# One stage of a decoder layer: mixer projections from rounded parts, and its order of work changed

## The chip, the cores and the metric

The kernel runs on one core of one Trainium2 chip. The core has five engines with queues of their own: PE (TensorE, matrix products), DVE (VectorE), ACT (ScalarE), POOL (GpSimd) and SP (SyncE, which issues DMAs). They order their work among each other by semaphores. The metric is the time of one execution on the device in microseconds (us); three executions of the kernel before took 2155.66, 2158.6 and 2159.18 us, the median is 2158.6.

## The reference, cut to what matters

A layer of a decoder for 64 sequences of 128 tokens with 256 features. It has three blocks, each followed by a residual and a layer norm: a recurrent mixer, an attention over a context, and a mixture of experts with a shared expert. Only the mixer is touched:

```python
xn = _layernorm(x, ln_gamma, ln_beta)
k = einsum('btc,dc->btd', xn, Wk); v = einsum('btc,dc->btd', xn, Wv); r = einsum('btc,dc->btd', xn, Wr)
td, tf = sigmoid(time_decay), sigmoid(time_first)
kv = k * v
csum = cumsum(kv * power(td, t_idx), axis=1)          # along the 128 tokens
shifted = concatenate([zeros, csum[:, :-1]], axis=1)
wkv = tf * kv + td * shifted
out = einsum('btc,dc->btd', sigmoid(r) * wkv, Wo)
x = _layernorm(x + out)
```

All inputs and results are float32.

## The kernel before, in words

The kernel runs five stages one after the other, with a barrier between them: tables and constants, the mixer, attention, experts, and the last combination. All rows of x stay on the chip during the mixer. The mixer takes them in 16 groups of four sequences (512 rows); 128 tokens lie on the partitions, or, after a turn, 128 of the 256 features. For a group g the work is:

- `moments_in` (DVE, L428 and L432): mean and variance of each row; `rstd_in` (POOL, L377 to L382): four instructions on columns of four numbers, of which L380 is a power with exponent -0.5; `norm_in` (ACT, L320): the normed rows xn.
- `turn` (PE, L267): eight transposes into two banks; `turned` (ACT, L328): the copy out of the banks, with gamma and beta, into xnt, of which there is one buffer.
- `project` (PE, L281): for each half c of the features the products for keys, values and gates. Each is made of two float32 matmuls, which TensorE runs as two passes each, so four matmul instructions stand in the trace. `keys` (ACT, L335) copies the keys out of their bank, `gate` (ACT, L341) takes the sigmoid.
- `keyed` (DVE, L448): keys times values; `decayed` (POOL, L394): times the decay; `summed` (DVE): a scan (L454), and an instruction that adds the present token (L458); `gated` (POOL, L402): times the gates, into y, of which there is one buffer.
- `mix` (PE, L292): the output product in two halves; `residual` (DVE, L463); then `moments_out`, `rstd_out` and `norm_out` as for the first norm, on the result.

Each engine has its order written out by hand, in a function `period(g)` that holds one group's central work and the beginnings and ends of its neighbours; it is called for g = 0, 1, in a hardware loop over 2 to 14, and for 15. PE's order is: project half 0 of g, mix half 0 of g-1, project half 1 of g, turn g+1, mix half 1 of g-1. POOL's is: rstd_in of g+1, decayed half 0, rstd_out of g-2, decayed half 1, gated both halves; `gated` waits until `mix` of g-1 has read y. DVE's is: residual half 1 of g-2, moments_in of g+1, keyed half 0, moments_out of g-2, summed half 0, residual half 0 of g-1, keyed half 1, summed half 1. ACT's is: keys and gate of half 0, norm_in of g+1, keys of half 1, norm_out of g-2, gate of half 1, turned of g+1. SP loads x group by group, the mixer's four weights right after the first group, and then the weights of the attention stage.

A function used by other stages, `split_product` (L1505), makes a product from operands that are cut into a high part, rounded to the type float32r, and the low part that is left: three matmuls of one pass for each chunk of 128 (high times high, high times low, low times high).

## Time and profile before

| | |
|---|---|
| three executions, median | 2158.6 us |
| the profiled execution | 2157.45 us |
| its span from first to last instruction | 2155.7 us |
| mean granted TensorE clock over the span | 0.972 |
| busy shares PE, DVE, ACT, POOL | 93%, 70%, 58%, 69% |

Times in the trace are counted from the start of the span. The mixer's first projection starts at 25.75 us, its last norm ends at 274.01 us, so it is about an eighth of the span. "Idle before" and the name behind the arrow tell how long an engine stood still and what released it. A granted clock of 1.00 is 2.4 GHz, half of it 1.2 GHz.

### The profile page before, as it was taken

To read this page: it belongs to the slowest core of one execution; us is meant where nothing else is said; L and a number is where in the kernel's file an instruction comes from. 1 tells how busy PE (TensorE), PEld (TensorE's weight loads), DVE (VectorE), ACT (ScalarE), POOL (GpSimd) and SP (SyncE) were. 2 spreads that over 40 slices of the span, in tenths; PEclk is the share of its full clock that TensorE was granted. 3 is DMA by queue.
4 is the path that set the end of the run, shared out by engine and by line. 5 is a ranking of instruction groups with operands and counts; after the bars stand their busy time and mean duration, and the time that the engine had idled before them with its cause. 6 is when DMAs were issued, how large, how long until landed. Compare 5 with 4: busy or idle time off the path is not lost. (4 is left out here: it accounts for less than half of the span.)

```text
span 2155.7 us, 51639 instructions
## 1 busy us (share of the span) xinstructions
PE 2007.5 (93%) x14104; PEld 1747.0 (81%) x14104; DVE 1505.7 (70%) x3607; ACT 1255.8 (58%) x3472; POOL 1487.6 (69%) x1739
## 2 busy tenths in 40 slices
PE   5999859999999999975999999999999999579998
PEld 2555548888888788765999999999999999558886
DVE  3666636877878778764677778888888888335554
ACT  2555446665666666632677777777777777324443
POOL 2666521577776767674577778888888888459764
PEclk9999979999999999997999999999999999789999
DMA  4300013233242242322767777677777777366642
GB/s 130 98 0 0 0 44 128 80 109 128 78 146 89 78 156 78 98 70 65 232 227 241 233 233 229 230 235 236 233 233 234 234 234 234 122 228 234 197 167 98
DMA packets 244902, 329.87 MB, mean 153 GB/s; under 512 B 50074, under 2 KB 167234, under 8 KB 244836
## 3 DMA queue, kind: packets, MB, share of 16 engines
q1 hardware_dynamic: 218788, 279.97, 40.3%
q0 software_dynamic: 26048, 49.10, 6.2%
q8 instruction: 32, 0.52, 0.1%
q14 instruction: 34, 0.28, 0.0%
HBM read 236.17 MB, written 77.18 MB: 145 GB/s over the span
## 5 line engine op out<-in xcount | busy, mean ns | idle before, releaser
L1191 POOL DMA_INDIRECT slot_token<-a_entry,a_slot_i x256 | 263.2, 1028 | 112.1 <-issue 71.6
L1687 POOL DMA_INDIRECT part_rows<-e_out,e_dest x184 | 210.7, 1145 | 74.0 <-issue 66.0
L1820 ACT ACTIVATE e_sg<-e_g 128x256 f32<-128x256 f32 x368 | 141.8, 385 | 197.9 <-PE e_g L1512 197.5
L1679 POOL DMA_INDIRECT e_xg<-x_rows,e_tok x188 | 196.6, 1046 | 85.9 <-issue 56.2
L1869 DVE TENSOR_TENSOR e_h<-e_sg,e_u 128x256 f32<-128x256 f32 x368 | 157.9, 429 | 94.1 <-PE e_u L1512 40.4
L1011 ACT ACTIVATE a_prob<-a_s,a_ntop 128x128 f32<-128x128 f32 x512 | 180.9, 398 | 0.9 <-DVE a_ntop L1382 0.7
L1695 POOL TENSOR_TENSOR e_wd1l<-e_raw_d,e_wd1h 128x256 fp32r<-128x256 f32 x184 | 145.4, 826 | 18.2 <-ACT e_wd1h L1800 17.6
L1695 POOL TENSOR_TENSOR e_wd0l<-e_raw_d,e_wd0h 128x256 fp32r<-128x256 f32 x184 | 146.1, 830 | 14.2 <-ACT e_wd0h L1800 13.5
L1884 DVE TENSOR_SCALAR e_out<-e_d,e_dest 128x256 f32<-128x256 f32 x184 | 80.7, 480 | 95.6 <-PE e_d L1512 95.6
L1512 PE MATMUL e_d<-e_wd1h,e_ht1h 128*128 128x256 f32 x368 | 109.2, 297 | 24.5 <-issue 24.5
L866 PE MATMUL a_o<-a_wo,a_ot 128*128 128x256 f32 x512 | 123.2, 384 | 8.3 <-DVE a_ot L1449 8.3
L1011 ACT ACTIVATION_READ_ACCUMULATOR a_prob<-a_s,a_ntop 128x1 f32 x512 | 122.1, 238 | 0.0
L866 PEld LDWEIGHTS a_o<-a_wo,a_ot 128*128 128x128 f32 x512 | 93.4, 192 | 19.2 <-DVE a_ot L1449 8.9
L2127 ACT ACTIVATE f_sg<-f_g 128x512 f32<-128x512 f32 x52 | 31.1, 598 | 133.2 <-PE f_g L1512 133.2
L1512 PE MATMUL e_d<-e_wd0h,e_ht0h 128*128 128x256 f32 x368 | 108.0, 293 | 0.0
L1512 PE MATMUL e_g<-e_xth,e_wg1h 128*128 128x256 f32 x368 | 103.9, 282 | 2.2 <-DVE e_xtl L1855 2.2
L1512 PE MATMUL e_g<-e_xth,e_wg0h 128*128 128x256 f32 x368 | 104.3, 283 | 1.4 <-DVE e_xtl L1855 1.4
L1512 PE MATMUL e_d<-e_wd1l,e_ht1h 128*128 128x256 f32 x368 | 105.1, 286 | 0.0
L1512 PE MATMUL e_d<-e_wd1h,e_ht1l 128*128 128x256 f32 x368 | 105.1, 286 | 0.0
L1512 PE MATMUL e_d<-e_wd0l,e_ht0h 128*128 128x256 f32 x368 | 104.3, 283 | 0.0
L1512 PE MATMUL e_d<-e_wd0h,e_ht0l 128*128 128x256 f32 x368 | 104.1, 283 | 0.0
L1512 PE MATMUL e_u<-e_xth,e_wu1h 128*128 128x256 f32 x368 | 104.1, 283 | 0.0
(332 smaller groups left out, 7464.6 us busy)
## 6 DMA issues: line engine op xcount, KB each, us to landing
e_raw_g<-in_eg SPq DMA_DIRECT2D x94, 512.0 KB
e_raw_u<-in_eu SPq DMA_DIRECT2D x94, 512.0 KB, 5.5
e_raw_d<-in_ed SPq DMA_DIRECT2D x93, 512.0 KB
part_rows<-a_zero SPq DMA_DIRECT2D x16, 2048.0 KB
f_part<-part_rows SPq DMA_DIRECT2D x16, 2048.0 KB, 9.5
x<-in_x SPq DMA_DIRECT2D x16, 512.0 KB, 3.6
x_rows<-x SPq DMA_DIRECT2D x16, 512.0 KB
out_rows<-f_res SPq DMA_DIRECT2D x16, 512.0 KB, 9.9
```

The source lines that it names most:

```text
L866: last = pe.matmul(bank_o[:, 0:D], ot[:, m, :], wo[:, m, :], start=(m == 0), stop=(m == IC - 1))
L1011: last = act.activation(prob[b % 2][:, h, :], bank_s[r][:, m * T:(m + 1) * T], ACT.Exp, bias=ntop[b % 2][:, h:h + 1], accum_out=den[b % 2] ...
L1191: pool.indirect_dma_start(k.slot_tok, bass.IndirectOffsetOnAxis(ap=slot_i[:, j, q:q + 1], axis=0), entry[:, j, q, :], None, bounds_check=S ...
L1512: last = pe.matmul(out, a, b, start=(n == 0 and t == 0), stop=(n == len(chunks) - 1 and t == 2))
L1679: pool.indirect_dma_start(xg[a][:, n, :], None, k.x2_d, bass.IndirectOffsetOnAxis(ap=tok[a][:, n, 0:1], axis=0))\
L1687: pool.indirect_dma_start(k.part_d, bass.IndirectOffsetOnAxis(ap=dest[a][:, n, 1:2], axis=0), out[a][:, n, :], None).then_inc(put[a], 16)
L1695: pool.tensor_tensor(wd[par][1][:, m, :], raw_d[par][:, m, :], wd[par][0][:, m, :].bitcast(F32), ALU.subtract).then_inc(dl_rdy, 1)
L1820: act.activation(sg[m % 2][:], bank_g[m % 2][:, 0:SETW], ACT.Silu).then_inc(sg_rdy, 1)
L1869: dve.tensor_tensor(hid[m % 2], sg[m % 2][:], bank_u[m % 2][:, 0:SETW], ALU.mult)\
L1884: dve.tensor_scalar(out[a][:, n, :], bank_d[0:RT, (n % 2) * D:(n % 2 + 1) * D], gate[:, n, 2:3], None, ALU.mult).then_inc(out_rdy, 1)
L2127: act.activation(sg[m % 2][:], bank_g[m % 2][:], ACT.Silu).then_inc(sg_rdy, 1)
```

## The change

Five things are changed in the mixer; the other stages only slice a constant that has become twice as wide.

1. The three projections are made by `split_product`. Gamma is multiplied into the weights, whose high and low parts are cut once at the start (`weights_high` on ACT, `weights_low` on DVE); beta times the weights is a vector for each projection, computed once by PE (`offsets`) and added where keys, values and gates leave their banks. The turned rows are cut for every group: ACT copies the high part, DVE subtracts it from the bank (`turned_low`). xnt now has two buffers of two parts.
2. PE's order in a period is: project half 0 of g, turn g+1, project half 1 of g, and both halves of mix of g-1 at the end.
3. y has two buffers, so `gated` waits for `mix` of g-2, not g-1.
4. The roots of both norms are one chain (`root`) on eight columns: that of group g+2 on its way in and that of g-2 on its way out. It stands between the two calls of `decayed`. The moments on the way in are taken two groups ahead.
5. ACT's order is: keys, gate (half 0), turned, keys, gate (half 1), norm_in of g+2, norm_out of g-2. DVE's: both residuals and moments_out of g-2, keyed half 0, moments_in of g+2, summed half 0, keyed half 1, turned_low of g+1, summed half 1. The hardware loop has two periods in its body.

```diff
-                        for q in range(DC):
-                            last = pe.matmul(bank[:], w[n][:, q, c * P:(c + 1) * P], xnt[:, q, :],
-                                             start=(q == 0), stop=(q == DC - 1))
-                        last.then_inc(kvr_done, 1)
+                        high, low = parts[n]
+                        cols = slice(c * P, (c + 1) * P)
+                        split_product(pe, bank[:], [((high[:, q, cols], low[:, q, cols]), (xnt[par][0][:, q, :], xnt[par][1][:, q, :]))
+                                                    for q in range(DC)]).then_inc(kvr_done, 1)
...
-                def period(g):
-                    project(g, 0)
-                    if at_least(g, 1):
-                        mix(g - 1, 0)
-                    project(g, 1)
+                def period(g, par):
+                    project(g, par, 0)
                     if more(g):
                         turn(g + 1)
+                    project(g, par, 1)
                     if at_least(g, 1):
-                        mix(g - 1, 1)
-
+                        mix(g - 1, 1 - par, 0)
+                        mix(g - 1, 1 - par, 1)
+
+                def offsets():
+                    pe.wait_ge(w_in, DMA + 64)
+                    for i, n in enumerate("kvr"):
+                        for c in range(DC):
+                            for q in range(DC):
+                                last = pe.matmul(bank_o[0][:, i * DC + c:i * DC + c + 1], w[n][:, q, c * P:(c + 1) * P],
+                                                 k.bet[:, q:q + 1], start=(q == 0), stop=(q == DC - 1))
+                    last.then_inc(off_done, 1)
...
+                def period(g, par):
                     keys(g, 0)
                     gate(g, 0)
                     if more(g):
-                        norm_in(g + 1)
+                        turned(g + 1, 1 - par)
                     keys(g, 1)
+                    gate(g, 1)
+                    if more(g, 2):
+                        norm_in(g + 2)
                     if at_least(g, 2):
                         norm_out(g - 2)
...
+                    pool.tensor_scalar(ve[:, cols], mv[:, cols, 1], EPS, None, ALU.add).then_inc(rs_rdy, 1)
+                    pool.tensor_scalar(nm[:, cols], mv[:, cols, 0], -1.0, None, ALU.mult).then_inc(rs_rdy, 1)
+                    pool.wait_ge(rs_rdy, ONE + 4 * n + 2)
+                    pool.tensor_tensor(rs[:, cols], ve[:, cols], k.mhalf[:, cols], ALU.pow).then_inc(rs_rdy, 1)
+                    pool.wait_ge(rs_rdy, ONE + 4 * n + 3)
+                    pool.tensor_tensor(off[:, cols], nm[:, cols], rs[:, cols], ALU.mult).then_inc(rs_rdy, 1)
...
+                def gated(g, par, c):
                     pool.wait_ge(wkv_rdy, ONE + DC * g + c + 1)
                     pool.wait_ge(sr_rdy, ONE + DC * g + c + 1)
-                    pool.wait_ge(o_done, ONE + 2 * g)
...
+                    if at_least(g, 2):
+                        pool.wait_ge(o_done, ONE + 2 * (g - 1))
+                    pool.tensor_tensor(y[par][:, c, :], run[:, c, :], sr[:, c, :], ALU.mult).then_inc(y_rdy, 1)
+
+                def period(g, par):
                     decayed(g, 0)
-                    if at_least(g, 2):
-                        rstd_out(g - 2)
+                    root(g + 2, 0 if more(g, 2) else TG, 2 * TG if at_least(g, 2) else TG)
                     decayed(g, 1)
...
+                    gated(g, par, 0)
+                    gated(g, par, 1)
...
+                def turned_low(g, par):
+                    for c in range(DC):
+                        dve.wait_ge(xnt_rdy, ONE + DC * g + c + 1)
+                        dve.tensor_tensor(xnt[par][1][:, c, :], bank_t[c][:], xnt[par][0][:, c, :].bitcast(F32),
+                                          ALU.subtract).then_inc(xl_rdy, 1)
...
+                def period(g, par):
                     if at_least(g, 2):
+                        residual(g - 2, 0)
                         residual(g - 2, 1)
+                        moments_out(g - 2)
+                    keyed(g, 0)
+                    if more(g, 2):
+                        moments_in(g + 2)
+                    summed(g, 0)
+                    keyed(g, 1)
                     if more(g):
-                        moments_in(g + 1)
...
+                        turned_low(g + 1, 1 - par)
                     summed(g, 1)
 
                 moments_in(0)
+                moments_in(1)
+                weights_low()
+                turned_low(0, 0)
+                dve.wait_ge(low_rdy, ONE + LOWS)
                 periods(dve, period)
```

## Rows read from the trace of the kernel before

**Rows 1.** Busy time by engine, eight mixer periods; columns: us and (instructions) per engine, clock, DMA.
```profile
128.00:245.03 117.03, 117.03 (x385) 67.42 (x384) 78.62 (x193) 62.18 (x112) 77.89 (x96) 1.00 0.00 0
```
**Rows 2.** Timeline of TensorE in a period; columns: start, length in us, engine, line, instruction.
```profile
125.40 1.04 PE L267 MATMUL m_t<-ident,m_xn 128*128 128x128 f32 x8
126.27 1.89 PE L292 MATMUL m_o<-m_wo,m_y 128*128 128x256 f32 x8
128.00 1.88 PE L281 MATMUL m_k<-m_xnt,m_wk 128*128 128x512 f32 x4
```
**Rows 3.** Timeline of TensorE early in the attention stage, products from rounded parts.
```profile
291.21 0.40 PE L1512 MATMUL a_a<-a_xth,wg_h 128*128 128x512 f32 x1
...
293.03 0.39 PE L1512 MATMUL a_a<-a_xth,wg_l 128*128 128x512 f32 x1
```
**Rows 4.** Timeline of VectorE and GpSimd inside the mixer's loop.
```profile
117.22 0.69 DVE L448 TENSOR_TENSOR m_kv<-m_kc,m_v 128x512 f32<-128x512 f32 x1 [1.19 <-PE m_v L281]
117.82 1.40 DVE L428 BATCH_NORM_STATS2 m_stat<-x 128x6 f32 x4
...
119.47 1.22 DVE L454 TENSOR_TENSOR_SCAN m_run<-keep,wkv_in 128x512 f32<-128x512 f32 x1
...
120.73 0.75 DVE L458 SCALAR_TENSOR_TENSOR m_run<-m_kv,tf,m_run 128x512 f32<-128x512 f32 x1
...
121.40 0.69 DVE L463 TENSOR_TENSOR x<-m_o,x 128x512 f32 x1
...
121.65 1.04 POOL L380 TENSOR_TENSOR m_rs<-m_ve,mhalf 128x4 f32<-128x4 f32 x1
...
122.77 0.20 POOL L382 TENSOR_TENSOR m_off<-m_nm,m_rs 128x4 f32<-128x4 f32 x1
...
124.91 1.27 POOL L394 TENSOR_TENSOR wkv_in<-m_kv,decay 128x512 f32<-128x512 f32 x1 [1.93 <-DVE m_kv L448]
...
126.21 1.22 DVE L454 TENSOR_TENSOR_SCAN m_run<-keep,wkv_in 128x512 f32<-128x512 f32 x1 [1.47 <-POOL wkv_in L394]
...
128.25 2.50 POOL L402 TENSOR_TENSOR m_y<-m_run,m_sr 128x512 f32<-128x512 f32 x2 [2.07 <-DVE m_run L458]
```
**Rows 5.** Timeline of VectorE and GpSimd in period 0.
```profile
37.17 1.27 POOL L394 TENSOR_TENSOR wkv_in<-m_kv,decay 128x512 f32<-128x512 f32 x1 [3.88 <-DVE m_kv L448]
38.40 1.26 POOL L402 TENSOR_TENSOR m_y<-m_run,m_sr 128x512 f32<-128x512 f32 x1
38.48 2.27 DVE L454 TENSOR_TENSOR_SCAN m_run<-keep,wkv_in 128x512 f32<-128x512 f32 x1 [1.38 <-POOL wkv_in L394]
...
40.78 0.75 DVE L458 SCALAR_TENSOR_TENSOR m_run<-m_kv,tf,m_run 128x512 f32<-128x512 f32 x1
```
**Rows 6.** Groups of instructions to 270 us, the powers; columns: busy us, mean ns, idle before.
```profile
L380 POOL TENSOR_TENSOR m_rs<-m_ve,mhalf 128x4 f32<-128x4 f32 x31 | 32.2, 1038 | 2.6
...
L140 POOL TENSOR_TENSOR c_nrm<-c_nrm,c_half 40x1 f32<-40x1 f32 x1 | 0.6, 557 | 7.6 <-DVE c_nrm L166 7.6
```
**Rows 7.** Timeline of the mixer's start, and its last weight's DMA issue with us to landing.
```profile
14.95 0.47 SPq L241 DMA_DIRECT2D m_wo<-in_wo  x1
...
20.74 2.08 ACT L320 ACTIVATE m_xn<-x,m_off,m_rs 128x256 f32<-128x256 f32 x4 [12.97 <-POOL m_off L382]
...
22.86 1.97 PE L267 MATMUL m_t<-ident,m_xn 128*128 128x128 f32 x8 [10.62 <-ACT m_xn L320]
...
25.75 3.75 PE L281 MATMUL m_k<-m_xnt,m_wk 128*128 128x512 f32 x4 [0.91 <-issue]
...
40.12 1.98 PE L281 MATMUL m_k<-m_xnt,m_wk 128*128 128x512 f32 x4 [1.16 <-ACT m_xnt L328]
...
m_wo<-in_wo SPq DMA_DIRECT2D x1, 256.0 KB, 4.4
```
**Rows 8.** Timeline of the mixer's last period.
```profile
248.67 0.69 DVE L448 TENSOR_TENSOR m_kv<-m_kc,m_v 128x512 f32<-128x512 f32 x1 [2.74 <-PE m_v L281]
...
262.03 5.12 PE L292 MATMUL m_o<-m_wo,m_y 128*128 128x256 f32 x16 [3.08 <-POOL m_y L402]
```

More of the change, by code:

```diff
@@ L139, in _ @@
                 pool.wait_ge(cent, 1)
-                pool.tensor_tensor(nrm[:, 1:2], nrm[:, 0:1], half[0:G + E, :], ALU.pow).then_inc(root, 1)
+                pool.tensor_tensor(nrm[:, 1:2], nrm[:, 0:1], half[0:G + E, :], ALU.pow).then_inc(fill, 1)
             @block.scalar
@@ L218, in mixer_stage, with more @@
         o_done, h_rdy, stat2_rdy, mv2_rdy = p.sem("o_done"), p.sem("h"), p.sem("stat2"), p.sem("mv2")
-        ve2_rdy, rs2_rdy, off2_rdy, x1_rdy, kc_rdy = (p.sem(n) for n in ("ve2", "rs2", "off2", "x1", "kc"))
+        x1_rdy, kc_rdy = p.sem("x1"), p.sem("kc")
+        OUT = 4
         def at_least(g, n):
             return not isinstance(g, int) or g >= n
-        def more(g):
-            return not isinstance(g, int) or g + 1 < NG
+        def more(g, n=1):
+            return not isinstance(g, int) or g + n < NG
         def periods(eng, period):
-            period(0)
-            period(1)
-            with eng.Fori(2, NG - 1) as g:
-                period(g)
-            period(NG - 1)
+            period(0, 0)
+            period(1, 1)
+            with eng.Fori(1, NG // 2 - 1) as i:
+                period(2 * i, 0)
+                period(2 * i + 1, 1)
+            period(NG - 2, 0)
+            period(NG - 1, 1)
         with nc.Block() as block:
@@ L353, in period, with weights_high @@
                     if more(g):
-                        norm_in(g + 1)
+                        turned(g + 1, 1 - par)
                     keys(g, 1)
+                    gate(g, 1)
+                    if more(g, 2):
+                        norm_in(g + 2)
                     if at_least(g, 2):
                         norm_out(g - 2)
-                    gate(g, 1)
-                    if more(g):
-                        turned(g + 1)
+                def weights_high():
+                    act.wait_ge(w_in, DMA + 64)
+                    for n in "kvr":
+                        for c in range(DC):
+                            act.activation(parts[n][0][:, c, :], w[n][:, c, :], ACT.Identity, scale=k.gam[:, c:c + 1])\
+                               .then_inc(high_rdy, 1)
                 norm_in(0)
-                turned(0)
+                weights_high()
+                turned(0, 0)
+                norm_in(1)
+                act.wait_ge(low_rdy, ONE + LOWS)
                 periods(act, period)
@@ L431, in moments @@
                         apart(dve, k.past_dve)
-                        last = dve.bn_aggr(mvt[:, j, :], st[:, j, :])
+                        last = dve.bn_aggr(mv[:, first + j, :], st[:, j, :])
                     last.then_inc(mv_s, 1)
@@ L447, in keyed, with weights_low @@
                     dve.wait_ge(kc_rdy, ONE + DC * g + c + 1)
-                    dve.tensor_tensor(kv[:, c, :], kc[:, c, :], bank_v[c][:], ALU.mult).then_inc(kv_rdy, 1)
+                    dve.scalar_tensor_tensor(kv[:, c, :], bank_v[c][:], offset["v"][:, c:c + 1], kc[:, c, :],
+                                             ALU.add, ALU.mult).then_inc(kv_rdy, 1)
+                def weights_low():
+                    for i, n in enumerate("kvr"):
+                        for c in range(DC):
+                            dve.wait_ge(high_rdy, ONE + DC * i + c + 1)
+                            dve.scalar_tensor_tensor(parts[n][1][:, c, :], w[n][:, c, :], k.gam[:, c:c + 1],
+                                                     parts[n][0][:, c, :].bitcast(F32), ALU.mult, ALU.subtract)\
+                               .then_inc(low_rdy, 1)
+                    dve.wait_ge(off_done, 1)
+                    for i, n in enumerate("kvr"):
+                        dve.tensor_copy(offset[n][:], bank_o[0][:, i * DC:(i + 1) * DC]).then_inc(low_rdy, 1)
+                def turned_low(g, par):
+                    for c in range(DC):
+                        dve.wait_ge(xnt_rdy, ONE + DC * g + c + 1)
+                        dve.tensor_tensor(xnt[par][1][:, c, :], bank_t[c][:], xnt[par][0][:, c, :].bitcast(F32),
+                                          ALU.subtract).then_inc(xl_rdy, 1)
                 def summed(g, c):
```

130 lines of the change are left out of this document (57 added, 73 removed).

## The prediction

> **What bounds the kernel now.** I read the page first (TensorE is busy almost everywhere, so the change must be read in its own stage), then the busy times of the mixer's steady stretch [rows 1]: in 117.03 us, eight periods of a group each, TensorE has no idle time, at full granted clock, while VectorE, ScalarE and GpSimd are busy 67%, 53% and 67%. A period is 117.03/8 = 14.63 us. The timeline of TensorE [rows 2] splits it: turning a group 0.87 (125.40 to 126.27), one half of the output product 1.73 (126.27 to 128.00), so two halves 3.46, and six projection products the rest, 14.63 - 0.87 - 3.46 = 10.30, or 1.72 each. The reader is to see there that whatever shortens TensorE's work saves time only until another engine's own round is as long, so I then followed the round VectorE - GpSimd - VectorE in the timeline [rows 4], and what the two do to each other where they meet [rows 5].
>
> **TensorE's part.** A projection product becomes six matmuls of 128x512 on rounded parts. The attention stage has just these at full clock [rows 3]: from the first to the last start 1.82 us for 8 steps, 0.2275 each, so a product takes 6 x 0.2275 = 1.365 and a period 6 x 1.365 + 0.87 + 3.46 = 12.52. The waits ahead of the products are met early, as those in the period before are. The gain is 2.11 us a period if nothing else is late.
>
> **What is late next.** Each engine's new order, per period: ScalarE loses nothing (its copy of the turned rows is plain now); its 62.18/8 = 7.8 us stay far under 12. VectorE gains two subtractions from PSUM, priced by the product out of PSUM of the same shape, 0.69 at 117.22 [rows 4]: 1.4 more on 78.62/8 = 9.8 [rows 1], 11.2 of 12.5, no bound by its sum. GpSimd loses one of its two root chains. But the order makes a round: keys times values (first half), moments of the group after next, scan, root chain, decay (second half), scan, two residuals, moments of the finished group, and again keys times values. All of one period hangs on the one root chain now, since it takes both kinds of moments and stands ahead of the second decay on GpSimd. Start to start, from [rows 4]:
> the product of keys and values, now with an added scalar, like the 120.73 instruction, 0.67; moments to scan 1.65 (117.82 to 119.47); scan to root's power 2.18 (119.47 to 121.65; the two small instructions between them start only with the scan's and the next instruction's end); power to the last multiply 1.12 (121.65 to 122.77) plus x for eight columns instead of four; multiply to decay 0.20; decay to scan 1.30 (124.91 to 126.21); scan to the next instruction 1.26 (119.47 to 120.73); that to a residual 0.67 (120.73 to 121.40); two residuals 0.60 each (priced by 117.22 to 117.82, the same shape out of PSUM); moments 1.65. Sum 11.90 + x.
> The trace shows no power of eight columns. One of one column took 0.557, of four 1.038 [rows 6]: 0.160 a column, x = 4 x 0.160 = 0.64; bounds 0 (all fixed cost) and 1.04 (doubled). The round is then 12.54, level with TensorE's 12.52.
>
> **The meeting of scan and gate.** Before, the first gate product waits for the output product of the group before (y has one buffer), so it starts 2.04 us after the second scan has started (126.21 to 128.25, [rows 4]) and meets nothing. With two buffers of y that wait looks one period further back and is met. GpSimd then has the gate product ready behind the second decay, and VectorE's scan waits for that very decay: both start together. The trace has this case once, in period 0, where the gate has nothing to wait for [rows 5]: the decay starts at 37.17, the gate at 38.40, the scan at 38.48, and the scan takes 2.27 instead of 1.22; its follower starts 2.30 after it instead of 1.26. The gate's 1.26 isn't stretched. In the steady loop GpSimd is also that quick: its two gates there are one row of 2.50 [rows 4], so the waits in between cost nothing. So I add 2.30 - 1.26 = 1.04 to each round: 12.94 + x = 13.58. The bounds of this term are 0 (the scan gets in first) and 1.26 (a whole gate).
> The Trainium skill, "SBUF — State Buffer", section "Who interferes with whom", says that a VectorE instruction with two SBUF inputs contends with a GpSimd instruction that reads SBUF, that the first to issue holds the shared port for its whole instruction and the other blocks. The scan (two SBUF inputs) behind the gate in rows 5 agrees: it is the rule that speaks against letting the gate start early; by it a round has the 1.04, without it not. It also leaves the new subtractions from PSUM free of GpSimd, which none of the rows contradicts.
>
> **Sum along the time axis.** Prologue: ScalarE now cuts six weight pieces behind its first norm (done 22.82): at the norm's step of (2.08 - 0.59)/3 = 0.50 until 25.9. TensorE's 12 offset products (24 passes) start when the weights are there (issued until 14.95, 4.4 to land: 19.4), and at the cold step of the first turn (1.97/8 or a little less, 0.21) end about 24.5; then the turn, 1.8, and ScalarE's copies to 27.1, VectorE's subtractions to 28.1: first product at 28.2 instead of 25.75 [rows 7]. Of the 1.8 us that the half clock cost there (four matmuls from 25.75 take 3.75 instead of 1.88), I leave 0.5, as TensorE starts work earlier. First product of keys and values: 28.2 + 0.5 + 2.73 + 0.2 = 31.6.
> Periods 0 and 1 have no residuals nor finished moments: 10.09 + 0.64 = 10.73 each, so 31.6, 42.3, 53.05; with residuals and moments (2.85) the product of period 2 stands at 55.9. Periods 2 to 13 at 13.58: 163.0, so period 14 at 218.9. Period 14 has no moments ahead and four root columns: about 12.4, so period 15 at 231.3, against 248.67 before [rows 8]. From there the last output products started 13.36 later (262.03); now second product of keys about 4.1, decay behind the root at 5.6, scan 6.9, follower 9.2, gate 10.05, output product 11.35: at 242.7, so 19.3 earlier. The 16 matmuls took 5.12 after 3.08 of idling, where the steady stretch takes 3.46; they now follow 5.7 of idling, which I price at 0.8 more (0 to 1.8, if all run at the half clock's 0.43). The end of the stage comes 18.5 earlier. All later stages start from a barrier and their weights are long loaded; I let them shift unchanged (the root's constant is only sliced, and numbers rounded otherwise might move a token to another expert, priced at nothing, bounds some tenths of a us each way).
> The profiled execution took 2157.45 us, 1.75 around its span of 2155.7; the median of the runs is 1.15 above it. 2157.45 - 18.5 = 2139.
>
> **Rivals.**
> A. The scan gets in first, or the gate is late: 16 rounds without the 1.04 give 16.6 more, a round of 12.54 with TensorE gapless: 2122 to 2124. For it: the two starts in rows 5 are only 0.08 apart. Against: that one meeting went to GpSimd, whose next instruction waits in its own queue while the scan waits for a signal. 0.20.
> B. The root chain gets the port before the first scan instead, which then waits for its power; the second decay then hangs on VectorE: 0.67 + 1.65 + 2.6 (the root unhindered: power, multiply and x, 1.96, and two small instructions at 0.3, the multiply's 0.20 and its gap) + 1.93 + 0.75 + 1.30 + 2.30 + 0.67 + 1.2 + 1.65 = 14.7 a round, no gain in the loop: about 2155. For it: the chain now asks after one set of moments at once. Against: the rows show scan 119.47 first, in the same order of work. 0.06.
> C. Slower: TensorE, which waits about 1 us a period for the low part of the turned rows in my forecast, falls to its half clock in the loop. At half clock a matmul of 512 takes 0.43, so a period 24 us; from a share of 18% of the time at half clock on, 12.52 + 11.6 x 0.18 = 14.6, the change loses; at 30% a period is 16.0 and the time about 2175. For it: the output product of rows 8, 5.12 instead of 3.46 after 3.08 of idling. Against: after a gap of 1.16 at 40.12 [rows 7] four matmuls took 1.98, near the full clock's 1.88, and the gap here is shorter. 0.06.
> D. The parts cost as much as whole products, so the change is none for TensorE: rows 3 have the shape and the type; a period of 14.6 and the prologue of 2.5 would give 2160. 0.02.
>
> **How the numbers follow.** The forecast (the meeting takes place, x around 0.64) has 0.66. Its own range by x: 14 rounds (periods 0 to 13) of -0.64 to +0.40 give 2130 to 2145. The range takes in A below and some tenths of a us per round for the loop's longer body and more waits above (14 x 0.3 = 4): 2121 to 2150. About 0.2% (4.3 us) is what a measurement of this kernel can tell from no change. Faster by more: forecast, A, and a little of B, 0.87; within: most of B and half of D, 0.06; slower: C, half of D, and what I don't see, 0.07.
>
> **What would show it.** Right: a period of 13.3 to 13.9; in every one the second scan at about 2.27 and the first at 1.22, with the gate's start just ahead of it; a power of about 1.7; TensorE with one gap near 1 us a period, ahead of its first product, released by the low part of the turned rows; the first product at about 28. Wrong in the meeting: all scans at 1.22 and a period of 12.5 to 12.7 with TensorE gapless. Wrong in x: a power near 1.05 or 2.1. Wrong altogether: projection matmuls more than 0.24 apart, a granted clock under 1 in the loop, or a difference outside the mixer.

## The result: faster, by half of what was forecast

The changed kernel takes 2149.09 us (median of 7 runs, 2147.10 to 2152.84), the kernel before in the same comparison 2159.03 us (7 runs). The ratio is 0.9958, 95% interval 0.9947 to 0.9970: some 10 us, or 0.4%, faster. Executions of one kernel agree within 0.5% here, except one of the four of experiment 1, at 5040.81 us, which its ratio leaves out. The time lies in the forecast's range (2121 to 2150), but at its upper end. In the profiled executions the difference is 2157.45 - 2149.09 = 8.4 us, where the sum said 18.5.

Over the whole span the busy shares of PE, DVE, ACT and POOL are 93%, 72%, 58% and 69%, hardly other than before. The stretch 100 to 200 us lies in the mixer's loop (columns as in [rows 1]):

```profile
100.00:200.00 100.00, 91.88 (x425) 74.59 (x424) 85.83 (x185) 52.76 (x98) 60.76 (x57) 1.00 0.00 0
```

TensorE, which had no idle time in the loop before [rows 1], is now busy 91.9% of it, and VectorE rises from 67% to 86%. TensorE's products did become cheap; what sets the period now is the round of VectorE and GpSimd, as experiments 1 and 2 show. A period is 14.16 us, from the first product of keys and values of period 2 (57.20) to that of period 14 (227.07): 169.87/12. Before it was 14.63, and the forecast was 13.58. The timeline of VectorE, GpSimd and TensorE in one such round:

```profile
128.24 0.75 DVE L479 SCALAR_TENSOR_TENSOR m_kv<-m_v,m_bv,m_kc 128x512 f32<-128x512 f32 x1
...
128.91 1.40 DVE L459 BATCH_NORM_STATS2 m_stat<-x 128x6 f32 x4
...
130.56 1.22 DVE L503 TENSOR_TENSOR_SCAN m_run<-keep,wkv_in 128x512 f32<-128x512 f32 x1
...
132.75 1.67 POOL L417 TENSOR_TENSOR m_rs<-m_ve,mhalf 128x8 f32<-128x8 f32 x1
...
134.50 0.20 POOL L419 TENSOR_TENSOR m_off<-m_nm,m_rs 128x8 f32<-128x8 f32 x1
...
134.56 0.49 PE L1566 MATMUL m_k<-m_xnt0h,m_wkh 128*128 128x512 f32 x1 [1.24 <-DVE m_xnt0l L496]
134.66 1.30 POOL L425 TENSOR_TENSOR wkv_in<-m_kv,decay 128x512 f32<-128x512 f32 x1
...
135.90 1.31 POOL L434 TENSOR_TENSOR m_y<-m_run,m_sr 128x512 f32<-128x512 f32 x1
135.99 2.30 DVE L503 TENSOR_TENSOR_SCAN m_run<-keep,wkv_in 128x512 f32<-128x512 f32 x1 [1.56 <-POOL wkv_in L425]
...
138.32 0.75 DVE L507 SCALAR_TENSOR_TENSOR m_run<-m_kv,tf,m_run 128x512 f32<-128x512 f32 x1
...
139.00 1.28 DVE L512 TENSOR_TENSOR x<-m_o,x 128x512 f32 x2
...
140.52 1.41 DVE L459 BATCH_NORM_STATS2 m_stat<-x 128x6 f32 x4 [0.25 <-DVE x L512]
...
142.37 0.75 DVE L479 SCALAR_TENSOR_TENSOR m_kv<-m_v,m_bv,m_kc 128x512 f32<-128x512 f32 x1
```

Read from one `keyed` (L479) to the next, 128.24 to 142.37. The second scan at 135.99 takes 2.30, just behind the gate of 135.90; the first, at 130.56, takes 1.22. These two, the one power of 1.67 on eight columns, and TensorE's gap of 1.24 ahead of its first product, released by the low part of the turned rows (L496), are as forecast. Not foreseen are two delays behind the residuals (L512): the moments of 140.52 wait for VectorE's own residual, and `keyed` comes 1.85 after them, where the moments at 128.91 are followed by the scan after 1.65.

Two places outside the loop, TensorE at the mixer's start, and VectorE and TensorE at its end:

```profile
28.22 0.77 PE L1566 MATMUL m_k<-m_xnt0h,m_wkh 128*128 128x512 f32 x1 [1.46 <-issue]
...
31.77 0.59 PE L1566 MATMUL m_v<-m_xnt0h,m_wvl 128*128 128x512 f32 x1
32.20 0.40 PE L1566 MATMUL m_v<-m_xnt0h,m_wvh 128*128 128x512 f32 x1
...
34.07 0.39 PE L1566 MATMUL m_r<-m_xnt0h,m_wrl 128*128 128x512 f32 x1
```
```profile
238.45 1.41 DVE L459 BATCH_NORM_STATS2 m_stat<-x 128x6 f32<-128x256 f32 x4 [0.17 <-DVE x L512]
...
240.14 0.75 DVE L479 SCALAR_TENSOR_TENSOR m_kv<-m_v,m_bv,m_kc 128x512 f32<-128x512 f32 x1
...
251.50 6.66 PE L303 MATMUL m_o<-m_wo,m_y 128*128 128x256 f32 x16 [6.24 <-POOL m_y L434]
```

At the start the products are 0.43 us apart up to 31.77, twice the step of 0.23 behind it (32.20 to 34.07: 1.87 for 8 steps), so I read TensorE at its half clock, 1.2 GHz, until then. (The granted clock reads 1.00 for this stretch; experiment 9, with the same step of 0.43, has it at 0.50.) At the end, where the periods are written out and not in the loop, `keyed` of period 15 follows the moments after 1.69 (238.45 to 240.14), not 1.85. The last sixteen matmuls take 6.66, where [rows 8] had 5.12. The first turn of the attention stage stands at 272.93 (before: 281.51), and from there to the end of the span it is 1874.4 us (before: 1874.2). So in these two executions all of the difference arises in the mixer.

### The profile page after: what moved, and what is told of

The parts are those of the page before. It is cut to its first block and busy times, and to the rows that moved or that the text cites. A ratio compares the mean times of both kernels' runs of the same rounds, so it can differ in the third digit from the quotient of the medians.

```text
span 2147.3 us, 51908 instructions
## 1 busy us (share of the span) xinstructions
PE 1986.4 (93%) x14320; PEld 1788.0 (83%) x14320; DVE 1541.5 (72%) x3648; ACT 1255.4 (58%) x3478; POOL 1476.7 (69%) x1691
## 5 line engine op out<-in xcount | busy, mean ns | idle before, releaser
L1749 POOL TENSOR_TENSOR e_wd0l<-e_raw_d,e_wd0h 128x256 fp32r<-128x256 f32 x184 | 145.9, 827 | 14.6 <-ACT e_wd0h L1854 13.9
L1566 PE MATMUL e_d<-e_wd1h,e_ht1h 128*128 128x256 f32 x368 | 108.6, 295 | 24.5 <-issue 24.5
L1566 PE MATMUL e_g<-e_xtl,e_wg0h 128*128 128x256 f32 x368 | 104.2, 283 | 0.0
L1566 PE MATMUL e_u<-e_xtl,e_wu0h 128*128 128x256 f32 x368 | 104.2, 283 | 0.0
L1566 PE MATMUL e_u<-e_xth,e_wu0l 128*128 128x256 f32 x368 | 104.2, 283 | 0.0
```

Of the source, the lines that this page charges most:

```text
L1566: last = pe.matmul(out, a, b, start=(n == 0 and t == 0), stop=(n == len(chunks) - 1 and t == 2))
L1749: pool.tensor_tensor(wd[par][1][:, m, :], raw_d[par][:, m, :], wd[par][0][:, m, :].bitcast(F32), ALU.subtract).then_inc(dl_rdy, 1)
```

## The experiments

Each kernel is the kernel after with the edit shown. The period is that of the steady loop, read from the starts of the first `keyed` of successive periods.

**1. The gate behind the second scan.** The first `gated` waits for what the second one waits for anyway.

```diff
                 def gated(g, par, c):
-                    pool.wait_ge(wkv_rdy, ONE + DC * g + c + 1)
+                    pool.wait_ge(wkv_rdy, ONE + DC * g + 2)
```


> Edit: the first gate product of a period waits for both halves of the summed rows, so it starts behind the second scan and its follower. Theory (the gate's meeting with the second scan lies on the round that sets the period): every scan takes 1.22 us again, the period falls from 14.16 to 13.1 us, TensorE's gap ahead of its first product from about 1.1 to near 0.1, and 16 rounds of 1.05 make the time about 2132 us. Rival (something else holds the scan, or another wait is as late): the second scan stays at 2.3, or it shrinks and the period doesn't; about 2149 us.

Measured: 2131.58 us, ratio to the kernel before 0.9873 (0.9848 to 0.9898). The period is 13.08, and every scan of the loop takes 1.22 or 1.23. VectorE and GpSimd in a period, and the same stretch of 100 us as above:

```profile
121.63 0.75 DVE L479 SCALAR_TENSOR_TENSOR m_kv<-m_v,m_bv,m_kc 128x512 f32<-128x512 f32 x1
...
129.36 1.23 DVE L503 TENSOR_TENSOR_SCAN m_run<-keep,wkv_in 128x512 f32<-128x512 f32 x1 [1.55 <-POOL wkv_in L425]
...
131.53 2.54 POOL L434 TENSOR_TENSOR m_y<-m_run,m_sr 128x512 f32<-128x512 f32 x2 [2.21 <-DVE m_run L507]
...
134.67 0.75 DVE L479 SCALAR_TENSOR_TENSOR m_kv<-m_v,m_bv,m_kc 128x512 f32<-128x512 f32 x1
```
```profile
100.00:200.00 100.00, 99.86 (x471) 82.86 (x470) 83.96 (x197) 60.66 (x111) 66.26 (x61) 1.00 0.00 0
```
The scan of 129.36 runs alone, and both gates follow it as one row of 2.54. The price of the meeting is thus 14.16 - 13.08 = 1.08 a period, and moving one wait is worth 17.5 us, more than the whole change (16.2 of them up to the attention's first turn, which stands at 256.73; 1.2 of these are the last sixteen matmuls, 5.50 instead of 6.66). The forecast's Rival A had this round at 12.54, 0.54 too short, as the forecast's own was 0.58 too short (13.58 against 14.16). About the same half microsecond is missing with and without the meeting, so it lies in the rest of the round.

**2. The outgoing moments behind the first `keyed`.** This lets VectorE do something else while the second residual's result settles.

```diff
                         residual(g - 2, 1)
-                        moments_out(g - 2)
                     keyed(g, 0)
+                    if at_least(g, 2):
+                        moments_out(g - 2)
```


> Edit: the moments of the finished group stand behind the first product of keys and values instead of ahead of it. Theory (the 0.55 us a period that the forecast lacks are VectorE's waits for its own results: moments behind the residual, product behind the moments): the product covers the first of them, the round shrinks by 0.3 to 0.5, the period to 13.7, the time to about 2143 to 2145 us. Rival (the round is closed by TensorE or ScalarE, not by VectorE's own waits): period and time stay, 14.16 and 2149.

Measured: 2138.05 us (ratio 0.9910, 0.9888 to 0.9933), period 13.84. VectorE:

```profile
138.82 1.28 DVE L512 TENSOR_TENSOR x<-m_o,x 128x512 f32 x2
...
140.02 0.74 DVE L479 SCALAR_TENSOR_TENSOR m_kv<-m_v,m_bv,m_kc 128x512 f32<-128x512 f32 x1
...
142.58 1.40 DVE L459 BATCH_NORM_STATS2 m_stat<-x 128x6 f32 x4 [0.17 <-issue]
```
Residuals to the next instruction now take 1.20 (138.82 to 140.02), just the 2 x 0.60 of the forecast, where they took 1.52; so 0.32 of the missing half microsecond goes with the moments' wait for the result of VectorE's own residual. The other 0.2 has moved: it stands ahead of the second moments (0.17, no releaser in the trace). The time fell by 11.0 instead of the 4 to 6 expected: periods 1 and 14 became 0.98 and 1.81 shorter too, and the last sixteen matmuls took 5.17 instead of 6.66; up to the attention's first turn (265.74) the gain is 7.2, and 4 us lie behind it, where nothing was changed (below, what stays open).

**3. Both edits**, the diffs of 1 and 2 together.

> Both edits: gate behind the second scan's follower, moments behind the first product. Theory (one round, the terms add until TensorE's 12.5 is the longest): 14.16 - 1.05 - 0.45 = 12.66, TensorE with gaps of 0.1 to 0.2 us a period, time about 2126 us. Rival (a third thing, such as the keys behind the norms on ScalarE, is late next): the period stays above 13.0, about 2132 us.

Measured: 2135.53 us (0.9897, 0.9873 to 0.9920), periods of 13.2 to 13.3: slower than the first edit alone. The rival with the new round through ScalarE holds:

```profile
133.70 2.08 ACT L340 ACTIVATE m_xn<-x,m_off,m_rs 128x256 f32 x4 [3.46 <-POOL m_off L419]
...
135.68 2.07 ACT L366 ACTIVATE x<-x,m_off,m_rs  x4
...
137.66 0.67 ACT L355 ACTIVATE m_kc<-m_k,m_bk 128x512 f32<-128x512 f32 x1
...
138.36 0.75 DVE L479 SCALAR_TENSOR_TENSOR m_kv<-m_v,m_bv,m_kc 128x512 f32<-128x512 f32 x1 [0.39 <-ACT m_kc L355]
```
ScalarE does both norms (2.08 and 2.07) as soon as the root is there, and the keys stand behind them; `keyed` waits for them (0.39). Experiment 6 tests this.

**4. Only the old wait of the gate for the mix.** Does the second buffer of y bring the meeting, as the forecast argued?

```diff
-                    if at_least(g, 2):
-                        pool.wait_ge(o_done, ONE + 2 * (g - 1))
+                    if at_least(g, 1):
+                        pool.wait_ge(o_done, ONE + 2 * g)
```


> Edit: the gate waits for the output product of the group before, as with one buffer of y. By the forecast's reason (the second buffer lets the gate start early) the gate would be held, the meeting with the second scan gone, and the time near 2132 us. By the trace after the change (that output product ends near 133.3, the gate starts at 135.90) the wait is met anyway through TensorE's new order: scans stay at 2.3, the time at 2149 us.

Measured: 2145.32 us (0.9934, 0.9914 to 0.9953), and neither of the two pictures, but one after the other. In periods 1 to 4 the scan meets no gate. In period 3 (13.08 long; first row of the first fence) the gate waits for TensorE's output product until VectorE is past the scan. In period 4 (the other rows) it waits too, but then meets the instruction behind the scan, which takes 1.72 instead of 0.75, and the period is 14.04 all the same. From period 5 on the gate meets the scan again, and a period takes 14.1 to 14.2 (second fence, period 7):

```profile
79.15 2.96 POOL L434 TENSOR_TENSOR m_y<-m_run,m_sr 128x512 f32<-128x512 f32 x2 [1.50 <-PE m_o L303]
...
90.75 1.22 DVE L503 TENSOR_TENSOR_SCAN m_run<-keep,wkv_in 128x512 f32<-128x512 f32 x1 [1.54 <-POOL wkv_in L425]
...
91.88 1.30 POOL L434 TENSOR_TENSOR m_y<-m_run,m_sr 128x512 f32<-128x512 f32 x1 [1.16 <-PE m_o L303]
92.00 1.72 DVE L507 SCALAR_TENSOR_TENSOR m_run<-m_kv,tf,m_run 128x512 f32<-128x512 f32 x1
```
```profile
126.83 3.62 PE L303 MATMUL m_o<-m_wo,m_y 128*128 128x256 f32 x16
...
133.04 1.29 POOL L434 TENSOR_TENSOR m_y<-m_run,m_sr 128x512 f32<-128x512 f32 x1
133.12 2.30 DVE L503 TENSOR_TENSOR_SCAN m_run<-keep,wkv_in 128x512 f32<-128x512 f32 x1 [1.55 <-POOL wkv_in L425]
```
In period 3 it is the gates that are held: the first starts 0.21 behind VectorE's instruction (78.94, 0.75 long), and the two take 2.96 instead of 2.54. Late in the loop the output product (126.83, 3.62 long) has ended before the gate is ready at 133.04. The second buffer is therefore only needed for the meeting at first. In the steady state TensorE, with its new order and shorter products, is far enough ahead: the old wait is met, and gate and scan start together. The forecast's reason is half right.

**5. Whole products.** The projections are made as two float32 matmuls with the high parts only; the low parts are cut but do not enter the result.

```diff
-                        split_product(pe, bank[:], [((high[:, q, cols], low[:, q, cols]), (xnt[par][0][:, q, :], xnt[par][1][:, q, :]))
-                                                    for q in range(DC)]).then_inc(kvr_done, 1)
+                        for q in range(DC):
+                            last = pe.matmul(bank[:], high[:, q, cols].bitcast(F32), xnt[par][0][:, q, :].bitcast(F32),
+                                             start=(q == 0), stop=(q == DC - 1))
+                        last.then_inc(kvr_done, 1)
```


> Edit: the changed kernel with its three projections made as before, two float32 matmuls of two passes each, on the high parts alone (the low parts are still cut but not used, so the result lacks them); order, gates and root chain as changed. Theory (the price of a product is what the change gains, the new order gains nothing by itself): TensorE's period is 14.63 again and longer than the round's 14.16, the start and the last period are 2 us longer each, time about 2157 to 2160 us, that of the kernel before. Rival (the gain comes from the order): about 2149 us or less.

Measured: 2157.08 us (0.9993, 0.9983 to 1.0002), the period 14.63 again, TensorE busy 100% of the stretch 100 to 200. The new order, the single root and the second buffers without the cheaper products bring nothing that can be told from no change. This rules out Rival D as well. The cheaper products in the old order were not run, so it is not shown what they would bring alone.

**6. ScalarE's outgoing norm behind the second keys**, in addition to edits 1 and 2 (two more periods are written out ahead of the loop).

```diff
                     keys(g, 1)
+                    if at_least(g, 3):
+                        norm_out(g - 3)
                     gate(g, 1)
                     if more(g, 2):
                         norm_in(g + 2)
-                    if at_least(g, 2):
-                        norm_out(g - 2)
```


> Edit: gate behind the second scan and moments behind the first product, as in the run with both, and on ScalarE the norm on the way out stands one period later, behind the second keys, so that no norm of it is ahead of the next keys. Theory (in the run with both, the two norms ahead of the keys closed a round of 13.3 us through ScalarE): without that the period is the longer of TensorE's own 12.73 and the round's 13.08 - 0.32 = 12.76, so 12.8, and the time about 2126 us. Rival (ScalarE was not what held the run with both; the product that waited 0.39 us for its keys would have waited for something else): the period stays at 13.2 to 13.3, 2135 us.

Measured: the period as expected, 12.76, TensorE without any idle time; the time not, 2134.9 us (0.9876, 0.9859 to 0.9894). Of the 2.3 us by which the last period's first `keyed` came earlier than in experiment 1 (222.59 against 224.90) nothing was left at the attention's first turn (256.88 against 256.73). The end of the mixer shows where it went:

```profile
227.32 0.74 DVE L482 SCALAR_TENSOR_TENSOR m_kv<-m_v,m_bv,m_kc 128x512 f32<-128x512 f32 x1
...
228.10 0.24 POOL L417 TENSOR_SCALAR m_ve<-m_mv 128x4 f32<-128x4 f32 x1 [2.74 <-ACT x L368]
...
230.00 1.27 POOL L428 TENSOR_TENSOR wkv_in<-m_kv,decay 128x512 f32<-128x512 f32 x1
```
GpSimd's last root waits 2.74 for ScalarE's norm, and the decay queued behind it starts 2.68 after its `keyed` (227.32 to 230.00; 1.5 in experiment 1). The last output product then starts only 0.5 earlier than in experiment 1 (235.95 against 236.46), and its sixteen matmuls take 6.54 instead of 5.50. So the keys behind the norms were what held experiment 3. The 3.3 us by which this kernel is slower than experiment 1 lie behind the mixer (below, what stays open).

**7. The root behind the second decay** on GpSimd, with ScalarE's norms one period later, instead of edits 1 and 2 (two more periods are written out here too).

```diff
                     decayed(g, 0)
-                    root(g + 2, 0 if more(g, 2) else TG, 2 * TG if at_least(g, 2) else TG)
                     decayed(g, 1)
+                    root(g + 2, 0 if more(g, 2) else TG, 2 * TG if at_least(g, 2) else TG)
...
                     keys(g, 0)
+                    if more(g):
+                        norm_in(g + 1)
                     gate(g, 0)
...
                     keys(g, 1)
+                    if at_least(g, 3):
+                        norm_out(g - 3)
                     gate(g, 1)
-                    if more(g, 2):
-                        norm_in(g + 2)
-                    if at_least(g, 2):
-                        norm_out(g - 2)
```

> Edit: the changed kernel with the root chain behind the second decay on GpSimd, and ScalarE's norms moved so that they have a period's time (norm on the way in behind the next period's first keys, on the way out behind its second keys); the gates follow the roots, so none is ready when the second scan starts. Theory (one root chain between the two decays closes the round, with the gate's meeting): the round then no longer holds the roots' 4.1 us nor the meeting, TensorE's 12.73 is the longest, period 12.7 to 13.0, time 2125 to 2131 us. Rival (VectorE's own work with its waits, about 12 us, and new meetings of its scans with the small root instructions fill the period): 13.5 or more, 2138 us or more.

Measured: 2136.37 us (0.9885, 0.9867 to 0.9903); periods of 12.9 and 13.2 take turns, 13.05 in the mean:

```profile
130.65 1.23 DVE L505 TENSOR_TENSOR_SCAN m_run<-keep,wkv_in 128x512 f32<-128x512 f32 x1 [0.21 <-POOL wkv_in L427]
...
134.59 0.21 POOL L421 TENSOR_TENSOR m_off<-m_nm,m_rs 128x8 f32<-128x8 f32 x1
...
134.94 1.41 DVE L461 BATCH_NORM_STATS2 m_stat<-x 128x6 f32 x4 [0.80 <-POOL m_off L421]
```
No scan meets a gate any more (1.22 and 1.23), but the moments now wait for the root's last multiply, since they write the buffer of means and variances that the root reads. One wait has taken another's place, and the mean period is that of experiment 1.

**8. In the last period alone, the root behind the second decay**, on top of experiment 6.

```diff
                     decayed(g, 0)
-                    root(g + 2, 0 if more(g, 2) else TG, 2 * TG if at_least(g, 2) else TG)
+                    if more(g):
+                        root(g + 2, 0 if more(g, 2) else TG, 2 * TG if at_least(g, 2) else TG)
                     decayed(g, 1)
+                    if not more(g):
+                        root(g + 2, TG, 2 * TG)
```


> The three edits together (gate behind the second scan, outgoing moments behind the first keyed product, ScalarE's outgoing norm behind the second keys), and in the last period alone GpSimd's root behind the second decay. Without that last edit the period was 12.76, but the last second scan came 4.0 us behind its keyed product, because GpSimd's root, which stood ahead of the decay, waited 2.74 us for ScalarE's norm. Expected: period 12.76 again, the last decay 0.7 behind the keyed product, the last scan at 229.4 instead of 231.31, the last sixteen matmuls some 1.9 us earlier, first turn of the attention at 255.0 instead of 256.88; time 2132 to 2133 against 2134.9. The rival: the root is now in the gates' way, the first of the last two gates waits 2 us for it, and nothing is gained (2135).

Measured: 2132.11 us (0.9878, 0.9862 to 0.9895), as expected, but by another way:

```profile
229.80 1.22 DVE L509 TENSOR_TENSOR_SCAN m_run<-keep,wkv_in 128x512 f32<-128x512 f32 x1 [1.38 <-POOL wkv_in L428]
...
233.09 0.20 POOL L422 TENSOR_TENSOR m_off<-m_nm,m_rs 128x4 f32<-128x4 f32 x1
233.24 2.49 POOL L437 TENSOR_TENSOR m_y<-m_run,m_sr 128x512 f32<-128x512 f32 x2
...
235.79 5.35 PE L305 MATMUL m_o<-m_wo,m_y 128*128 128x256 f32 x16 [3.94 <-POOL m_y L437]
```
The scan is earlier, yet the two gates now wait for the root (233.09), so the output product starts at 235.79 against 235.95: the rival. The gain at the attention's start (255.53 against 256.88) is that the last matmuls take 5.35 instead of 6.54. This kernel and experiment 1 are the fastest, and not told apart.

**9. to 11. A warm start.** 28 transposes of the identity ahead of the offsets and 6 behind the first turn; in 9 on the kernel after, in 10 with edit 1 and in 11 with all edits (10 and 11 with the last period of experiment 8).

```diff
+                def idle_products(n):
+                    for i in range(n):
+                        pe.transpose(bank_o[1][:, 0:P], k.ident[:], k.ident[:])
...
+                idle_products(28)
                 offsets()
                 turn(0)
+                idle_products(6)
                 pe.wait_ge(low_rdy, ONE + LOWS)
```


> The kernel after, with 28 transposes of the identity (128x128, into a bank that is not yet used) ahead of the 24 one-column products of the offsets, and 6 more behind the first turn. The cold-clock theory: in the changed kernel the first twelve products start at 28.22 but are 0.43 us apart until 31.77 and 0.23 afterwards, so eight and a half of them cost 0.2 us too much, and the first keyed product comes at 33.17 where 31.6 was forecast. If the extra transposes bring the clock up before 28.22, the products are 0.23 apart from the start and the first keyed product comes at 31.3 to 31.6; the time is then about 1.5 us shorter, 2147.5 against 2149.1. The rival: the 5 us of one-column products behind the transposes, or the wait of 1.46 us behind the turn, let the clock fall again, the products are 0.43 apart as before, and first keyed product (33.2) and time (2149) stay.

> The kernel after with the gate behind the second scan (period 13.08, 2131.6 by itself), the extra transposes at the start, and the last period's root behind its second decay. If the start gains 1.5 and the end 0.7: 2129.4. If neither gains: 2131.6.

> All edits together: period 12.76, last decay ahead of the root, extra transposes at the start. Expected 2131 if both the end (1.9) and the start (1.5) gain over the 2134.9 of the three edits; 2135 if neither does. Against the kernel with the late gate alone (2131.6): the shorter period is worth 13 x 0.32 = 4 us, so that 2128 would follow if nothing behind the mixer took it back.

Measured: 2156.71 us for the first (0.9988, 0.9979 to 0.9998), 2139.33 for the second, 2134.09 for the third. TensorE's start in the second, and then in the first:

```profile
27.28 0.60 PE L1575 MATMUL m_k<-m_xnt0h,m_wkh 128*128 128x512 f32 x1 [0.23 <-issue]
27.72 0.39 PE L1575 MATMUL m_k<-m_xnt0l,m_wkh 128*128 128x512 f32 x1
```
```profile
27.58 0.77 PE L1572 MATMUL m_k<-m_xnt0h,m_wkh 128*128 128x512 f32 x1 [1.11 <-issue]
28.15 0.63 PE L1572 MATMUL m_k<-m_xnt0l,m_wkh 128*128 128x512 f32 x1
```
In the second the products are 0.23 apart from the second one on, and from the first of them to the first `keyed` it is 3.26 (27.28 to 30.54); in the first they are still 0.43 apart and it is 5.05 (27.58 to 32.63), in the third likewise, and in the kernel after 4.95 (28.22 to 33.17). So the cold clock cost the changed kernel some 1.7 us there, and with this prologue the clock is up for the projections in one of the three profiled executions. Two stretches of the first, during the offsets' products and during the projections (columns as in [rows 1], the clock third from the end), show that it went as the rival in the expectation has it:

```profile
20.00:21.00 1.00, 1.00 (x11) 1.00 (x11) 0.00 (x0) 0.00 (x0) 0.92 (x2) 1.00 0.57 199
28.00:30.00 2.00, 2.00 (x6) 1.52 (x6) 0.00 (x0) 0.49 (x1) 0.00 (x0) 0.50 0.13 38
```
The clock was up behind the 28 transposes and fell while the one-column products ran: in the first kernel they are 0.11 apart up to 21.5 and 0.21 from there on. The Trainium skill, "TensorE: Matmul & The Clock Gate", Part 1, warns that the number of cold matmuls differs from run to run; these three, with one prologue, agree.

The second is 7.8 us slower than experiment 1 all the same, the first 7.6 slower than the kernel after. Most of that loss is far from the edit, in TensorE's waits (us in total, times, longest) at the end of the experts, in the kernel after, the first, and the third:

```profile
PE e_d L1566 <- issue: 24.5, 1, 24.5
```
```profile
PE e_d L1572 <- issue: 32.0, 1, 32.0
```
```profile
PE e_d L1579 <- issue: 24.5, 1, 24.5
```
**12. The same 34 transposes behind the mixer's last output product**, where TensorE waits for the attention anyway.

```diff
                 mix(NG - 1, 1, 0)
                 mix(NG - 1, 1, 1)
+                idle_products(34)
```
(here they write bank_t[0], which is free by then)

> The kernel after with the same 34 transposes of the identity, but all behind the mixer's last output product, in the 14.8 us in which TensorE waits for the attention's weights (34 x 0.24 = 8 us at the half clock, so they end inside it). The two kernels with 34 transposes at the start and the loop otherwise as in the kernel after or with the late gate lost about 8 us far behind the mixer: TensorE's wait of 24.5 us at the end of the experts, with no releaser in the trace, was 32.0 there. Theory: what counts is where the instructions behind lie in TensorE's stream, which the 34 shift, whatever they do; then the wait is 32.0 here too and the time 2156 to 2157. Rival: the earlier start and clock, or the different mixer, does it: then the wait stays 24.5 and the time 2149.

Measured: 2154.5 us (0.9990, 0.9981 to 1.0000), 5.4 above the kernel after (the attention began 1.1 earlier, 271.86, as the last matmuls took 5.36), with this wait:

```profile
PE e_d L1571 <- issue: 32.0, 1, 32.0
```
So neither the clock at the start nor the mixer's order is needed for it: with 34 more instructions, at either place (the second kernel of the three had it too), this wait is 32.0 instead of 24.5. In the third kernel, which has two more periods written out and the other edits as well, it is 24.5 again; which of these does it was not tested.

The kernel tells what lies in the wait. The loop over the experts has 80 rounds of two items, whatever the routing, and skips those that have no work. The matmuls of 92 items stand in the trace (2208 of e_d, 24 for each), so 34 rounds are skipped, and the wait lies between the last round with work and the work behind the loop. As an estimate a skipped round costs TensorE 24.5/34 = 0.72 us, and 0.94 where the wait is 32.0; GpSimd stands still there too, for 19.1 us in the kernel after. Why the price differs stays open; the trace names no releaser. The Trainium skill, "Runtime: NRT & Kernel Launch", section "Instruction fetch mechanics", says that a taken branch to a page of code which is not held makes the engine wait for its fetch. That would fit a price that depends on where the code lies, but the DMA view of the wait lists no packet of the two queues named `instruction`, neither in the kernel after nor in the three with 32.0, though it lists 11 of them from 400 to 480 us. So the trace doesn't support this reading.

## Why the prediction was right in direction and wrong in size

| step | forecast | measured | later by |
|---|---|---|---|
| first product of keys and values | 31.6 | 33.17 | (1.6) |
| the same of period 2 | 55.9 | 57.20 | 1.3 |
| periods 2 to 13 | 163.0 | 169.87 | 6.9 |
| period 14 | 12.4 | 13.07 | 0.7 |
| to the last output product | 11.35 | 11.36 | 0 |
| its sixteen matmuls | 5.92 | 6.66 | 0.7 |

Together 9.6 of the 9.9 us that are missing (18.5 forecast; the attention's first turn came 8.6 earlier).

- **What failed: "Sum 11.90 + x", two of its ten terms.** The two residuals and the following moments were priced from rows where nothing depends on the instruction ahead [rows 4]. Residuals to moments took 1.52, not 2 x 0.60, as the moments wait for the residual's result; experiment 2 removes just this 0.32. Moments to `keyed` took 1.85, not 1.65, with no releaser shown; experiment 2 only moved this 0.2. (In every second period it is 1.65 and 1.77, nearly the same in sum.) The other eight terms agree within 0.04 each: 13.58 + 0.32 + 0.20 + 0.03 = 14.13. Over periods 2 to 13 this is the table's 6.9 us. The second delay stands almost only inside the hardware loop: in the written-out periods 14 and 15 the two take 1.45 and 1.69, and in experiment 6 the same code takes 4.04 from `keyed` to the scan in the written-out periods 2 and 3 and 4.21 in the loop. The bounds of the sum allowed for such waits ("some tenths of a us per round") but only as a margin; the period the text named as right, 13.3 to 13.9, did not hold.
- **Periods 0, 1 and 14.** The sum gave the root of periods 0 and 1 eight columns, where the code has four: period 0 took 10.15 and not 10.73. Period 1 took 13.88 instead of 13.58, so that of the 1.6 us at the start only 0.3 came back; that the rest nearly cancels is luck. Period 14's "about 12.4" was given without its terms; it took 13.07, and the wait for the residual's result is 0.25 of the 0.67 between them.
- **Mis-sized: "I leave 0.5" of the half clock at the start.** It cost some 1.7 (experiments 9 to 11). TensorE's earlier work, the offsets' one-column products, did not raise the clock.
- **Mis-sized: the last sixteen matmuls "0.8 more".** They took 6.66 after 6.24 of idling, 1.5 more than in [rows 8]; the upper bound given, 1.8, held. The length of the idling alone, by which the forecast priced them, does not set it: in experiment 12 they took 5.36 after 6.20 (mean granted clock over them 0.69, in the kernel after 0.55).
- **Held: the meeting.** 2.30 in every period as in [rows 5], and worth 1.08 a period by experiment 1. The rule cited with it (the first to issue holds the port) is borne out: with the gate behind, the scan is back at 1.22, and in experiment 4 VectorE or GpSimd is held, whichever comes second. **Half right: its reason**, the second buffer; experiment 4 shows the meeting with the old wait, once TensorE is ahead.
- **Held: x.** The power of eight columns took 1.67, so x = 0.63 against 0.64.
- **Held: the first product** (28.2 and 28.22), the tail up to the output product, the unchanged later stages (1874.2 and 1874.4).
- **Nearly held, without effect: TensorE's own period.** Its matmuls in the mixer are 0.2333 apart, not 0.2275 [rows 3], so 36 of them take 0.21 more: 12.73, as the first products of successive periods in experiment 1 show (128.85, 141.58, 154.31). Experiment 6's period of 12.76 is also what the round gives there (13.08 - 0.32), so it does not tell which of the two sets it.
- **Rivals.** A did not occur, and when it was brought about (experiment 1) it was 13.08 and 2131.6, not 12.54 and 2122 to 2124, by the same missing half microsecond. B did not occur (the first scan takes 1.22). C did not: the granted clock in the loop is 1.00. D is ruled out by experiment 5.

What stays open: why the instruction behind the moments comes 0.1 to 0.2 later inside the hardware loop than in periods that are written out; and why the time from the attention's first turn to the end is 1870 to 1878 us in kernels whose mixer alone differs and whose wait at the experts' end is 24.5 to 24.8. In experiment 6 most of the excess lies ahead of the experts' first transposes, 745.1 us behind that turn (741.0 in the kernel after, 739.0 in experiment 2). A part of the difference between experiments 1, 2, 6 and 8 lies in that scatter.

## What to carry to other kernels

When a change makes the bound engine quicker, the next bound is a round through several engines, and it has to be summed from rows in which each instruction depends on the one ahead as it will in the new order: an independent neighbour's start-to-start hides the wait for a result, and this term's 0.32 a round was more than half of this forecast's error in the loop. Look at what an engine that became free starts doing at the same time as the critical instruction: here a wait put behind one more pair of instructions was worth 17.5 us, the whole rewrite 10. And compare the stages that were not touched, since added instructions can lengthen a wait far behind them.

## What the runs showed that was not expected

- 34 more instructions on TensorE cost 7.5 us some 1600 us later, where the loop over the experts skips its rounds without work (24.5 to 32.0, experiments 9, 10 and 12), and nothing there in experiment 11.
- Five microseconds of one-column products (19.68 to 24.82 in the kernel after) and the turn behind them leave TensorE at its half clock: the next products are 0.43 apart until 31.77.
- A one-core loop with TensorE at 99.9% busy (experiment 1) need not be bound by TensorE: its first products of successive periods start 12.73 apart (128.85, 141.58, 154.31) while VectorE's `keyed` start 13.08 apart, so it is catching up on a backlog, and VectorE's round sets the time. At 180.25 it has caught up, and from there on its first products are 13.0 to 13.1 apart as well.
